# Side jobs of an attention stream moved to other turns, and one copy moved from VectorE to ScalarE

## What was changed

VectorE's ranking is cut into eleven stages, one in every second step from step 79 of a group on, instead of eight consecutive steps from 77. Position sums, ranks and statistics are now listed ahead of the q and k copies (`take_qk`) of their step. The loads' statistics and the normalization go to odd steps. GpSimd's sorts and router powers come one step later, bias jobs from the eleventh on two steps later, and the ranks' way back (`rank_out`, `rank_tables`, `router_out`) in the next group. The copy of the position sums from PSUM (`take_sums`, 32 x 392) leaves VectorE and is done by ScalarE in `take_out`.

```diff
-    VB_AT, OUT_AT, IN_AT, KB_AT, RANK_AT = 10, 41, 49, 58, 77
+    VB_AT, OUT_AT, IN_AT, KB_AT, RANK_AT = 10, 41, 49, 58, 78
     def sums_at(j):
-        return max(H1 * j + 17, j // GROUP * NH + 42 + 6 * (j % GROUP))
+        return max(H1 * j + 18, j // GROUP * NH + 42 + 6 * (j % GROUP))
+    KB_STEPS = [KB_AT + 2 * j + 2 * (KB_AT + 2 * j >= RANK_AT) for j in range(JOBS)]
+    def kb_job(t, g):
+        return KB_STEPS.index(t - g * NH) if g + 1 < NG and t - g * NH in KB_STEPS else None
+    def rank_step(t):
+        g, m = divmod(t - NH - RANK_AT - 1, NH)
+        return (g, m // 2) if 0 <= g < NG - 1 and m % 2 == 0 and m // 2 < len(STAGES) else (None, None)
+    STAGES = ("low", "top", "top", "top", "top", "above", "tied", "order", "score", "sum", "share")
...
# SyncE
-                n = at(t, g, KB_AT + 7, 8, 4)
-                if n is not None and g + 1 < NG:
-                    bias_out(g + 1, n)
+                for n in range(4):
+                    if g + 1 < NG and t - g * NH == KB_STEPS[4 * n + 3] + 1:
+                        bias_out(g + 1, n)
-                if t - g * NH == 85 and g:
+                if t - g * NH == 95 and g:
                     slots_out(g - 1)
-                if t - g * NH == 95 and g:
-                    router_out(g - 1)
+                if t - g * NH == 11 and g > 1:
+                    router_out(g - 2)
+            router_out(NG - 2)
...
# TensorE
-                if t - g * NH == RANK_AT + 14 and g:
-                    rank_out(g - 1)
+                if t - g * NH == 6 and g > 1:
+                    rank_out(g - 2)
...
# ScalarE, take_out
                 cp(oT[DH1:2 * DH1, u % PAIRS, :], psum[0:DH1, bank, NT:2 * NT]).then_inc(o_ok, 1)
+                p = u % 6
+                cp(qx[DH1:KQ, 2 * p:2 * p + 2, :],
+                   psum[DH1:KQ, bank, 0:2 * NT].rearrange("p (e n) -> p e n", e=2)).then_inc(a_ok, 1)
...
# GpSimd
-                    if k == sums_at(j) + 3:
+                    if k == sums_at(j) + 4:
                         sort_sums(j)
-                if s == 69 and g:
+                if s == 70 and g:
                     router_scales(g - 1)
-                if s == 71 and g:
+                if s == 72 and g:
                     router_products(g - 1)
...
# VectorE, step t
                 if 0 <= t - 2 < TOTAL:
                     take_pT(t - 2)
-                if t >= 4 and t % 2 == 0 and (t - 4) // 2 < TOTAL // 2:
-                    take_sums((t - 4) // 2)
+                g = group_at(t)
+                n = at(t, g, VB_AT + 1, 2, JOBS)
+                if n is not None and g:
+                    add_values(g - 1, n)
+                rank_stage(*rank_step(t))
+                statistics(t, g)
                 j, p = (t - 5) // H1 + 1, (t - 5) % H1 // 2
                 if t >= 5 and t % 2 == 1 and j < nimg:
                     take_qk(j, p)
...
# VectorE, statistics(t, g): h2_statistics at 51 + 2 n, h2_moment at 52 + 2 n, h2_product at 53 + 2 n, h2_variance at 68 (as before)
-                n = at(t, g, 10, 1, GROUP)
+                n = at(t, g, 3, 2, GROUP)
                     ln_stats(g + 1, n)
-                n = at(t, g, 28, 1, GROUP)
+                n = at(t, g, 25, 2, GROUP)
                     ln_apply(g + 1, n)
```

More of the change, by code:

```diff
@@ L716, in x_bias @@
                     pe.wait_ge(kb_ok, JOBS * g + j)
-                if g > 1 and j == (RANK_AT + 1 - KB_AT) // 2:
+                if g > 1 and KB_STEPS[j] == RANK_AT + 2:
                     pe.wait_ge(r_low, 8 * (g - 2) + 1)
@@ L785, in rank_in @@
                 if g + 2 < NG:
-                    pe.wait_ge(kb_ok, JOBS * (g + 2) + (RANK_AT - 1 - KB_AT) // 2 + 1)
+                    pe.wait_ge(kb_ok, JOBS * (g + 2) + (RANK_AT - KB_AT) // 2)
                 pe.wait_ge(h2_ok, GROUP * (g + 1))
@@ L900, in _ @@
                     x_in(g + 1, n)
-                n = at(t, g, KB_AT, 2, JOBS)
-                if n is not None and g + 1 < NG:
+                n = kb_job(t, g)
+                if n is not None:
                     x_bias(g + 1, n)
@@ L911, in _ @@
             pe.wait_ge(h2_ok, GROUP * (NG - 1))
+            rank_out(NG - 2)
             for j in range(JOBS):
@@ L987, in _ @@
                     take_xT(g + 1, n)
-                n = at(t, g, KB_AT + 1, 2, JOBS)
-                if n is not None and g + 1 < NG:
+                n = kb_job(t - 1, g)
+                if n is not None:
                     take_bias(g + 1, n)
-                if t - g * NH == RANK_AT + 3 and g:
+                if t - g * NH == RANK_AT + 4 and g:
                     rank_exponent(g - 1)
@@ L1043, in _ @@
                     norm(g + 1)
-                if s == 69 and g:
+                if s == 70 and g:
                     router_scales(g - 1)
-                if s == 71 and g:
+                if s == 72 and g:
                     router_products(g - 1)
             for j in range(nimg):
-                if sums_at(j) + 3 >= TOTAL:
+                if sums_at(j) + 4 >= TOTAL:
                     sort_sums(j)
@@ L1099, in take_pT @@
                 v.tensor_copy(pT[0:TC, k % 2], psum[0:TC, T0, 0:2 * NT].rearrange("p (c n) -> p c n", c=2)).then_inc(pT_ok, 1)
[L1101 to L1106, removed]
             def take_y(j):
@@ L1184, in rank_top, with rank_above @@
                     v.match_replace(pool_of[n + 1], top[n], pool_of[n], -3e38).then_inc(r_low, 1)
-            def rank_choose(g):
+            def rank_above(g):
                 above, tied = low_a, low_b
@@ L1192, in rank_choose, with rank_tied @@
                 v.tensor_scalar(tied, low, t, None, ALU.is_equal).then_inc(r_step, 1)
+            def rank_tied(g):
+                tied = low_b
                 dve.wait_ge(r_step, 11 * g + 2)
@@ L1213, in rank_score, with rank_sum @@
                 v.reciprocal(isw[:, 1], low_b).then_inc(r_rank, 1)
+            def rank_sum(g):
                 dve.wait_ge(r_rank, 3 * g + 2)
@@ L1219, in rank_score, with rank_share @@
                 v.reciprocal(sinv, ssum1).then_inc(r_step, 1)
+            def rank_share(g):
                 dve.wait_ge(r_step, 11 * g + 11)
@@ L1229, in rank_tables, with rank_stage, statistics @@
                 v.tensor_scalar(router[:, :, 9], router[:, :, 6], 0.0, None, ALU.is_equal).then_inc(r_tab, 1)
+            def rank_stage(g, m):
+                if g is None:
+                    return
+                if STAGES[m] == "low":
+                    rank_low(g)
+                if STAGES[m] == "top":
+                    rank_top(g, m - 1)
+                if STAGES[m] == "above":
+                    rank_above(g)
+                if STAGES[m] == "tied":
+                    rank_tied(g)
+                if STAGES[m] == "order":
+                    rank_order(g)
+                if STAGES[m] == "score":
+                    rank_score(g)
+                if STAGES[m] == "sum":
+                    rank_sum(g)
+                if STAGES[m] == "share":
+                    rank_share(g)
+            def statistics(t, g):
+                n = at(t, g, 51, 2, GROUP)
+                if n is not None and g:
+                    h2_statistics(g - 1, n)
+                n = at(t, g, 52, 2, GROUP)
+                if n is not None and g:
+                    h2_moment(g - 1, n)
+                n = at(t, g, 53, 2, GROUP)
+                if n is not None and g:
+                    h2_product(g - 1, n)
+                if t - g * NH == 68 and g:
+                    h2_variance(g - 1)
+                n = at(t, g, 3, 2, GROUP)
+                if n is not None and g + 1 < NG:
+                    ln_stats(g + 1, n)
+                if t - g * NH == 19 and g + 1 < NG:
+                    ln_moments(g + 1)
+                n = at(t, g, 25, 2, GROUP)
+                if n is not None and g + 1 < NG:
+                    ln_apply(g + 1, n)
             for i in range(GROUP):
@@ L1253, in _ @@
                     take_y((t - 6) // H1 - 1)
[L1254 to L1257, removed]
                 n = at(t, g, OUT_AT, 1, GROUP)
@@ L1260, in _ @@
                     residual(g - 1, n)
[L1261 to L1284, removed]
-                n = at(t, g, 10, 1, GROUP)
[L1286 to L1289, removed]
-                n = at(t, g, 28, 1, GROUP)
-                if n is not None and g + 1 < NG:
-                    ln_apply(g + 1, n)
+                if t - g * NH == 7 and g > 1:
+                    rank_tables(g - 2)
+            rank_tables(NG - 2)
             for j in range(JOBS):
@@ L1303, in _ @@
             h2_variance(NG - 1)
[L1304 to L1309, removed]
+            for m in range(len(STAGES)):
+                rank_stage(NG - 1, m)
             rank_tables(NG - 1)
```

## What the kernel has to compute

```
h = tok(x)                                         # 64 images, 196 tokens, 192 wide
h = h + attn(layernorm(h))                         # 12 heads of 64
h = h + ffn(layernorm(h))
attn:  logits = (q k^T + q r_p_k) * scale          # r_p_k = tab_kv[iv] + tab_kh[ih]
       p = softmax(logits)
       out = (p v + p r_p_v) @ proj_w.T + proj_b   # r_p_v = tab_vv[iv] + tab_vh[ih]
ffn:   scores = sigmoid(normed @ Wr + br);  idx = top_k(-scores, k)
       w = scores / (sum(scores) + 1e-6)
```

## Baseline

| | |
|---|---|
| median of 3 runs | 4534.9 us (4532.05 to 4536.26) |
| the profiled execution: its time, its span | 4540.12 us, 4538.3 us |
| busy, whole span: TensorE / VectorE / ScalarE / GpSimd | 95% / 59% / 38% / 25% |
| TensorE busy, 600 to 3000 us | 394.06, 392.88, 393.46, 393.46, 393.40, 393.33 us of each 400 us |
| granted clock, 600 to 3000 us | 0.99 to 1.00 |

### Its profile

The page is one execution under the profiler, slowest core; times in us unless marked ns, Lnnn a source line. Parts: engine busy times, 40 slices in busy tenths (PEclk is TensorE's granted clock), DMA queues, the critical chain, the costliest instruction groups (busy, mean ns, idle before and its releaser), DMA issues. The chain is left out here.

```text
span 4538.3 us, 86950 instructions
## 1 busy us (share of the span) xinstructions
PE 4327.7 (95%) x30948; PEld 4212.0 (93%) x30948; DVE 2679.2 (59%) x7388; ACT 1733.5 (38%) x5674; POOL 1138.0 (25%) x1557
## 2 busy tenths in 40 slices
PE   6969999999999999999999999998489999999999
PEld 6959999999999999999999999998489999999999
DVE  3127667767767767776776776677444444444444
ACT  0014443443444344344344344333034444444443
POOL 0002222222222232232223222223122222222222
PEclk9979999999999999999999999999789999999999
DMA  7733121112112112012111111111201101001010
GB/s 219 214 86 74 32 51 28 36 42 41 33 38 47 31 36 52 20 39 50 25 44 47 28 36 44 30 33 26 55 28 29 29 28 28 28 28 29 29 29 22
DMA packets 243716, 209.07 MB, mean 46 GB/s; under 512 B 52100, under 2 KB 229481, under 8 KB 242928
## 3 DMA queue, kind: packets, MB, share of 16 engines
q1 hardware_dynamic: 224754, 187.43, 17.0%
q10 hardware_dynamic: 17500, 11.83, 0.9%
q0 software_dynamic: 1056, 4.45, 0.4%
HBM read 135.05 MB, written 68.56 MB: 45 GB/s over the span
## 5 line engine op out<-in xcount | busy, mean ns | idle before, releaser
L1036 POOL TENSOR_TENSOR arena<-arena 98x392 f32<-98x392 f32 x768 | 645.6, 841 | 2116.1 <-DVE arena L1094 2115.8
L951 ACT ACTIVATE arena<-banks,arena 98x196 f32<-98x196 f32 x1536 | 638.0, 420 | 1074.3 <-DVE arena L1089 1073.8
L858 PE MATMUL banks<-arena,sb_vx 98*96 98x196 f32 x3072 | 643.1, 332 | 0.4 <-ACT arena L967 0.4
L828 PE MATMUL banks<-sb_kx,arena 96*98 96x196 f32 x3072 | 642.4, 331 | 0.2 <-issue 0.2
L1089 DVE TENSOR_REDUCE arena<-banks 98x2 f32<-98x392 f32 x768 | 430.8, 561 | 161.4 <-PE banks L828 148.1
L828 PEld LDWEIGHTS banks<-sb_kx,arena 96*98 96x98 f32 x3072 | 464.3, 165 | 5.1 <-issue 0.7
L858 PEld LDWEIGHTS banks<-arena,sb_vx 98*96 98x96 f32 x3072 | 445.2, 165 | 5.8 <-issue 0.5
L1099 DVE COPY arena<-banks 98x392 f32<-98x392 f32 x768 | 426.4, 555 | 23.0 <-PE banks L837 22.4
L837 PE MATMUL banks<-sb_ident,arena 98*98 98x98 f32 x3072 | 390.3, 249 | 36.6 <-POOL arena L1036 21.5
L1082 DVE COPY arena<-banks 64x196 f32<-64x196 f32 x384 | 135.8, 354 | 452.5 <-PE banks L812 452.4
L837 PEld LDWEIGHTS banks<-sb_ident,arena 98*98 98x98 f32 x3072 | 323.8, 128 | 82.8 <-POOL arena L1036 53.8
(11 more groups left out here) (240 smaller groups left out, 8278.9 us busy)
## 6 DMA issues: line engine op xcount, KB each, us to landing
arena<-in_xI SPq DMA_DIRECT2D x72, 384.0 KB, 4.8
bias_rows<-arena SPq DMA_DIRECT2D x32, 588.0 KB, 4.0
arena<-bias_rows SPq DMA_DIRECT2D x256, 73.5 KB, 2.7
sum_rows<-arena SPq DMA_DIRECT2D x256, 73.5 KB, 2.5
arena<-sum_rows SPq DMA_DIRECT2D x128, 147.0 KB, 2.5
arena<-h_attended SPq DMA_DIRECT2D x128, 147.0 KB
arena<-h_by_class SPq DMA_DIRECT2D x224, 72.0 KB
h_attended<-arena SPq DMA_DIRECT2D x64, 147.0 KB
```

Source lines behind the costliest of these rows:

```text
L828: t = mm(psum[0:TC, L0 + k % 2, c * NT:(c + 1) * NT], qx[0:KQ, h, c * TC:(c + 1) * TC], kx[0:KQ, h, :], start=True, stop=True)
L858: t = mm(psum[0:KQ, bank_of(pair_use(u)), (k % 2) * NT:(k % 2 + 1) * NT], vx[0:TC, kc, k % H1, :], pT[0:TC, k % 2, kc, :], start=(kc == 0) ...
L951: e = nc.scalar.activation(prob[0:TC, k % 3, c, :], psum[0:TC, L0 + k % 2, c * NT:(c + 1) * NT], ACT.Exp, bias=nmax[0:TC, k % 3, c:c + 1], ...
L1036: tt(pr, pr, prec[0:TC, k % 3].rearrange("p (c o) -> p c o", o=1).broadcast_to([TC, 2, NT]), ALU.mult).then_inc(prob_ok, 1)
```

## A guess before measuring

TensorE was taken to bound the attention stream, so gains come only at its waits and their effect on the clock: 8.0 us a group, 56 us over seven groups, tail about even, giving 4479 us, range 4455 to 4512.

## On the chip

New time over old: 1.0068, so slower.

The changed kernel took 4563.3 us in the median (4560.3 to 4569.8) against 4533.5 us (4530.6 to 4536.3): the ratio is 1.0068, with a 95% interval of 1.0050 to 1.0085. It is slower by 0.7%, where 1.2% faster was forecast. The profiled execution took 4569.82 us, with a span of 4568.0 us. Over the whole span VectorE's busy time fell from 59% to 54%, ScalarE's rose from 38% to 42%, and GpSimd's stayed at 25%.

A forecast was written before the change was run, and what follows sets the result against it.

The forecast's parts named there:

- the sum of 8.0 us a group: Gains at TensorE's waits and from a lighter VectorE, together 8.0 us a group; over seven groups 56 us.
- the bias rows: Rival at each group's start: late first bias rows, TensorE waits some 6 us, loses 4 us of clock; 4550 us.
- slower: Outcome for the whole kernel: changed kernel slower, chance 0.06, against faster 0.89 and within 0.2% 0.05.
- GpSimd's router powers: TensorE's probability transposes wait for GpSimd: event costs 6.2 us, 1.2 us left, no clock fall; gain 5.0 us.
- Output transposes and rank transposes: TensorE's waits for VectorE's last position sums, 1.16 us, and at the rank transposes, 1.4 us, both go.
- ScalarE's copy of the sums: On ScalarE: the copy of the position sums fits into its idle time, at 40% busy.
- The term for a lighter VectorE: On VectorE, in each group: another 0.4 us gained from its lighter load.
- the forecast of no fall: Behind the transposes' wait for GpSimd: 1.2 us of wait leaves the clock at 1.00, as 1.2 and 1.4 us elsewhere.

## Looking back

### Why the prediction was wrong

The forecast was 4479 us, 56 us less than before, and the changed kernel took 4563.3 us, 30 us more.

**The main cause of the measured outcome.** The change made two new waits of TensorE, and they cost more than the rest of the change gave back. The larger: SyncE issues 22 loads for the next normalization as one block of 12.5 us, and it may begin only when the group's last bias job is done. The change moved that job two steps later. The first bias rows of the next group stand behind the block in SyncE's order, so they came late, and the logits waited 6.2 to 8.1 us at six group starts. With only the block put behind those rows, the kernel took 4511.0 us, 52.3 us less. The smaller: the sort of the position sums of a group's last image moved to GpSimd's turn 106 (steps counted from the group's start; 106 is step 10 of the next group), while the first value products, which need it, stand in TensorE's step 106: seven waits of 2.7 us. With only that sort two turns earlier, the kernel took 4524.8 us, 38.5 us less. With both it took 4474.9 us, 1.4% less than the kernel before (ratio 0.9859, interval 0.9842 to 0.9875).

**The step that failed** is the sum of 8.0 us a group: it holds gains alone, and puts the waits that the moved jobs bring at nothing. The runs showed 88.4 us of such loss in the kernel's time. For the bias rows the prediction named this loss, at 6 us of wait and 4 us of clock in each group and 4550 us in all, but left it out of the sum and gave "slower" a chance of 0.06. The price was near the measured one: 52.3 us over six waits is 8.7 us each. The chance was too low for what the trace before the change shows on SyncE: a gap of 2.5 us behind the block, from 1753.94 to 1756.49 us, before the next sums were ready. Two steps of delay are some 7.5 us (an estimate: a group's period of 361.9 us over its 96 steps, twice), more than that gap.

**The sort was overlooked altogether.** No term and no rival of the prediction names it. For the last image of a group the sort comes not one turn later but two, 106 in place of 104, because both the step of its loads and the distance of its sort behind them grew by one. Turn 106 of GpSimd needs the logits of step 106, so its work ends after TensorE has come to its side job of that step: in the group read the sort ended at 1822.80 us and the products, 2.7 us late, started at 1822.91 us. Before, the two turns between were the slack.

**GpSimd's router powers.** The forecast was that the transposes' wait of 2.8 us behind the router powers shrinks to 1.2 us (its own times, 1673.7 and 1672.4 us, make 1.3 us) and that the clock does not fall. The wait shrank to 1.5 us, but the clock did fall. With both losses undone, five of the six waits were followed by a fall that cost 1.7 us of full-speed work, 1.4 us on the mean of the six; before, the six falls cost 1.7 to 5.1 us, 3.7 us on the mean, so that the one group that the prediction read, at 3.4 us, was near the mean. The term thus gained 3.6 us a group instead of 5.0 us: 1.3 us of wait and 2.3 us of clock.

**Output transposes and rank transposes.** The forecast was that their waits of 1.16 and 1.4 us go, the first since the position sums' additions now run ahead of the q and k copies, the second since the rank transposes come a step later. Both are gone.

**ScalarE's copy of the sums.** The forecast was that it fits into ScalarE's idle time. It does: with the copy put back on VectorE the changed kernel took 4568.3 us, and the logits' waits stayed at 39.7 us in all; with both losses undone no wait of TensorE for this copy shows between 940 and 3040 us. A copy of 32 x 392 takes 476 ns on ScalarE and took 564 ns on VectorE.

**The term for a lighter VectorE**, 0.4 us a group, is not resolved. With the copy back on VectorE the changed kernel took some 5 us more, less than the 9.5 us over which its own four runs spread. What is shown is that the sum missed a gain: with both losses undone a group takes 352.3 us against 361.9 us on the mean of six, 9.6 us less, and the terms above make 6.2 us of it (3.6, 1.2 and 1.4). TensorE's idle time fell from 7.3 to 2.2 us a group over the same six groups, which is 5.1 us against 3.9 us of wait in these terms; another 2.2 us is neither idle time nor clock. Waits of the weight loads, which show only in part as idle time of the matmuls, may be part of it: the value products' loads waited 11.1 us in all for VectorE's additions between 940 and 3040 us, and no longer wait. The rest is not split up. That the kernel with both losses undone came to 4474.9 us, near the forecast 4479 us, is thus in part luck: a term that was too large, made good by a gain that was not in the sum.

**What a wait costs beyond itself.** The undone waits gave back more than their length: 8.7 us for one of 6.8 us on the mean (40.7 us over six), and 5.5 us for one of 2.7 us. In the group read the granted clock was 0.66 over the ten microseconds that hold each of the two. The four logits' matmuls took 1.60 us behind the wait and 0.83 us before it, which is the engine's lower level, 1.2 GHz, against 2.4 GHz. The Trainium skill ("TensorE: Matmul & The Clock Gate", section "What's actually happening") says that the clock has these two levels and follows how busy TensorE has been; the durations agree. Behind the wait of 6.8 us the clock was down already when work came back, at 0.50 from 1782 to 1784 us with the first matmul at 1783.80 us, so a part of that fall cost nothing.

### What to carry to other kernels

When a job is moved to a later place, list everything that waits for it, on every queue, and then what stands behind those waiters in their engine's order: a block of 12.5 us of issuing on SyncE, held back by two steps, delayed transfers that had nothing to do with the moved job. Check each moved producer against its consumer's step by number, for the last item of a series too, where two small shifts may add. Before a chance is given to a late transfer, read the gap that the queue has left, here 2.5 us, and compare it with the shift.

### What the runs showed of the hardware that was not expected

A block of loads can hold the queue that issues it for longer than one transfer takes. The 22 loads kept SyncE for 12.5 us, 0.57 us each, while a transfer of 73.5 KB on the same queue took 2.5 us from issue to landing. The Trainium skill ("DMA: Bandwidth & Descriptors", section "Issuing engines are not separate DMA queues") calls the time to initiate a DMA usually small beside the DMA itself; for one transfer these two figures agree with that, but 22 in a row added up, and with the block put behind the next bias rows the kernel took 52.3 us less. What sets the pace of 0.57 us is not shown.

Waits of equal length did not cost the same clock. In the changed kernel the transposes waited 1.46 to 1.48 us for GpSimd in each of six groups. Behind one of these waits the granted clock stayed at 1.00, behind four the fall cost 1.7 us of full-speed work, and behind one 3.4 us. With only the last sort moved two turns earlier, two of the six waits, of the same length, brought no fall. The window of one of these two:

```profile
1670.00:1680.00 10.00, 8.54 (x67) 8.13 (x65) 4.78 (x12) 4.54 (x17) 8.83 (x10) 1.00 0.00 0
```

So the absence of a fall behind the waits of 1.2 and 1.4 us in the kernel before, on which the forecast of no fall behind GpSimd's side work rested, did not show that a wait of that length is free of it in another place.
